# A vision tower in fp32: ScalarE copies eight of ten batches of turned probabilities instead of six, the first zeroes run as 32 narrow products, and calls are put in another order

## The diff under test

Three things change. The first zeroes are 32 products of 16 columns instead of 3 of 256. Of a half's ten batches of turned probabilities VectorE copies two (5 and 9) and ScalarE eight, where VectorE copied four. And calls change places in the lists of all four engines: on TensorE around the flips, contexts and the turning of the combine weights, on ScalarE in nearly all of the attention (among others, the high parts of experts 1 and 2 are made later, and the load of the Exp table comes after four score copies), on GpSimd the low part of expert 0. Small moves in VectorE's list are left out below.

```diff
@@ -47,7 +47,7 @@
 
 FQ = 4
 NF = -(-L // FQ)
-FLIP_DVE = (3, 5, 7, 9)
+FLIP_DVE = (5, 9)
 FLIP_ACT = tuple(n for n in range(NF) if n not in FLIP_DVE)
 
 NV = 3
@@ -58,7 +58,7 @@
 RS = 128
 RST = 500
 
-WARM_UP, TAIL_FILL = 3, 4
+WARM_UP, TAIL_FILL = 32, 4
 
 NE = NSH + E
 RING = 4
@@ -378,10 +378,10 @@
                 if s == MC - 1:
                     mm.then_inc(qk_done, 1)
 
-            def keep_clock(count, bank):
+            def keep_clock(count, bank, columns=256):
 
                 for _ in range(count):
-                    nc.tensor.matmul(ps[:, bank, 0:256], idle[:, 0:128], idle[:, :], start=True, stop=True)
+                    nc.tensor.matmul(ps[:, bank, 0:columns], idle[:, 0:128], idle[:, 0:columns], start=True, stop=True)
 
             def embed(t, c):
                 if t or c == 0:
@@ -594,7 +594,7 @@
                 mm.then_inc(row_done, 1)
 
             pe.wait_ge(idle_ready, 1)
-            keep_clock(WARM_UP, 0)
+            keep_clock(WARM_UP, 0, 16)
             embed(0, 0)
             embed(0, 1)
             embed(0, 2)
@@ -634,35 +634,35 @@
             scores(1, 1)
             flip(0, 0)
             flip(0, 1)
+            flip(0, 2)
             scores(1, 2)
-            flip(0, 2)
             flip(0, 3)
             values(1, 0)
             turn(1, 0)
             flip(0, 4)
             flip(0, 5)
             turn(1, 1)
+            turn(1, 2)
             flip(0, 6)
-            turn(1, 2)
+            values(1, 1)
             flip(0, 7)
             flip(0, 8)
-            values(1, 1)
+            turn(1, 3)
             flip(0, 9)
-            turn(1, 3)
-            context(0, 0)
-            context(0, 1)
             flip(1, 0)
             flip(1, 1)
+            context(0, 0)
             flip(1, 2)
             flip(1, 3)
-            project(0)
+            context(0, 1)
             flip(1, 4)
             flip(1, 5)
+            project(0)
             flip(1, 6)
             flip(1, 7)
-            mean(1, 0)
             flip(1, 8)
             flip(1, 9)
+            mean(1, 0)
             context(1, 0)
             variance(1, 0)
             context(1, 1)
@@ -683,9 +683,9 @@
             gate_up(3, 3, 0, 1, 2)
             gate_up(0, 0, 1, 0, 3)
             gate_up(1, 1, 1, 1, 4)
+            gate_up(2, 2, 1, 0, 5)
+            turn_combine()
             down(1, 1, 1, 0)
-            turn_combine()
-            gate_up(2, 2, 1, 0, 5)
             down(2, 0, 2, 1, start=True)
             first_row()
             gate_up(3, 3, 1, 1, None)
@@ -991,9 +991,9 @@
             softmax_top(0, 0)
             softmax_top(0, 1)
             softmax_bottom(0, 0)
-            softmax_bottom(0, 1)
             score_copy(1, 0, 0)
             score_copy(1, 0, 1)
+            softmax_bottom(0, 1)
             softmax_top(0, 2)
             score_copy(1, 1, 0)
             score_copy(1, 1, 1)
@@ -1001,26 +1001,22 @@
             softmax_bottom(0, 2)
             score_copy(1, 2, 0)
             score_copy(1, 2, 1)
-            flip_copy(0, 3)
             softmax_bottom(0, 3)
             softmax_top(1, 0)
             flip_copy(0, 5)
+            softmax_bottom(1, 0)
             softmax_top(1, 1)
-            flip_copy(0, 7)
-            softmax_bottom(1, 0)
+            softmax_top(1, 2)
             flip_copy(0, 9)
             softmax_bottom(1, 1)
-            softmax_top(1, 2)
+            softmax_bottom(1, 2)
+            softmax_top(1, 3)
             context_add(0, 0)
-            softmax_bottom(1, 2)
             context_add(0, 1)
-            softmax_top(1, 3)
-            flip_copy(1, 3)
             softmax_bottom(1, 3)
+            flip_copy(1, 5)
             residual(0)
-            flip_copy(1, 5)
             feature_pairs(1, 0)
-            flip_copy(1, 7)
             flip_copy(1, 9)
             centre(1, 0)
             deviation(1, 0)
@@ -1224,66 +1220,70 @@
             root(0, 0)
             split_high(0, 0)
             copy_rst(0)
-            split_high(1, 1)
-            split_high(2, 2)
             squares(0, 1)
             root(0, 1)
+            spread_odd(0)
             spread_even(0)
-            spread_odd(0)
-            load_table(1, ACT.Exp)
             copy_rst(1)
             score_copy(0, 0, 0)
             score_copy(0, 0, 1)
             score_copy(0, 1, 0)
             score_copy(0, 1, 1)
+            load_table(1, ACT.Exp)
             score_copy(0, 2, 0)
             score_copy(0, 2, 1)
+            spread_odd(1)
+            value_copy(0, 0)
+            distance_scores(0, 0)
             spread_even(1)
-            spread_odd(1)
-            distance_scores(0, 0)
             distance_scores(0, 1)
-            value_copy(0, 0)
             value_copy(0, 1)
             exponent(0, 0)
+            split_high(1, 1)
+            distance_scores(0, 2)
             exponent(0, 1)
-            distance_scores(0, 2)
             score_copy(1, 0, 0)
             score_copy(1, 0, 1)
             distance_scores(0, 3)
             score_copy(1, 1, 0)
+            flip_copy(0, 0)
             score_copy(1, 1, 1)
-            flip_copy(0, 0)
             flip_copy(0, 1)
+            exponent(0, 2)
+            split_high(2, 2)
             score_copy(1, 2, 0)
-            exponent(0, 2)
+            flip_copy(0, 2)
             score_copy(1, 2, 1)
             exponent(0, 3)
-            flip_copy(0, 2)
+            flip_copy(0, 3)
+            distance_scores(1, 0)
             value_copy(1, 0)
-            distance_scores(1, 0)
             flip_copy(0, 4)
+            exponent(1, 0)
             distance_scores(1, 1)
-            exponent(1, 0)
             flip_copy(0, 6)
+            distance_scores(1, 2)
+            flip_copy(0, 7)
+            flip_copy(0, 8)
             exponent(1, 1)
-            flip_copy(0, 8)
             value_copy(1, 1)
-            distance_scores(1, 2)
+            flip_copy(1, 0)
+            flip_copy(1, 1)
+            exponent(1, 2)
             distance_scores(1, 3)
             context_half(0, 0)
-            exponent(1, 2)
+            flip_copy(1, 2)
+            flip_copy(1, 3)
             context_half(0, 1)
-            flip_copy(1, 0)
-            flip_copy(1, 1)
-            flip_copy(1, 2)
             exponent(1, 3)
             load_table(2, ACT.Sqrt)
             flip_copy(1, 4)
             flip_copy(1, 6)
+            flip_copy(1, 7)
             flip_copy(1, 8)
             squares(1, 0)
+            context_half(1, 0)
             root(1, 0)
-            context_half(1, 0)
             context_half(1, 1)
             split_x(0)
             squares(1, 1)
@@ -1300,14 +1300,14 @@
             silu(4, 0, 3)
             silu(5, 1, 4)
             act_high(2, 2)
+            silu(6, 0, 5)
             combine_copy()
-            silu(6, 0, 5)
+            act_high(3, 3)
             split_high(RING, 0, 3)
-            act_high(3, 3)
             first_row()
-            silu(7, 1, 6)
             act_high(4, 0, 1)
             act_high(5, 1, 2)
+            silu(7, 1, 6)
 
             def expert(n, slot, last):
                 if not last:
@@ -1370,7 +1370,6 @@
                 nc.gpsimd.tensor_tensor(wlo[:, n, :], wst[:, n, :], whi[:, n, :].bitcast(F32),
                                         ALU.subtract).then_inc(wlo_ready, 1)
 
-            split_low(0)
             zero_probabilities()
             sine(0, 0)
             sine(0, 1)
@@ -1383,6 +1382,7 @@
             probabilities(1, 0)
             probabilities(1, 1)
             probabilities(1, 2)
+            split_low(0)
             probabilities(1, 3)
             split_low(1)
             split_low(2)
```

More of the change, by code:

```diff
@@ L614, in _ @@
             query_key(0, 0, 1)
+            query_key(0, 1, 0)
             mean(0, 1)
-            query_key(0, 1, 0)
             query_key(0, 1, 1)
@@ L967, in _ @@
             embed(1)
+            tables(0)
             feature_pairs(0, 1)
-            tables(0)
             shuffle(0, 0)
@@ L980, in _ @@
             score_copy(0, 0, 1)
+            shuffle(1, 0)
             cosine(1, 0)
-            shuffle(1, 0)
             score_copy(0, 1, 0)
@@ L1043, in _ @@
             gate_times_up(3, 1, 3)
+            gate_times_up(4, 0, 0, 1)
             route_weights()
-            gate_times_up(4, 0, 0, 1)
             gate_times_up(5, 1, 1, 2)
@@ L1049, in _ @@
             act_low(4, 0, 1)
+            gate_times_up(7, 1, 1, 4)
             act_low(5, 1, 2)
-            gate_times_up(7, 1, 1, 4)
             def expert(n, slot, last):
```

## What the kernel has to compute

```python
h = concat([class_token, patches(x) @ W.T + b]) + pos_embedding         # 16 x 37 x 256
n = layernorm(h)
q, k, v = rope(n @ w_q.T), rope(n @ w_k.T), n @ w_v.T                     # 16 heads of 16
rel = rel_emb[clip(pos[None, :] - pos[:, None], -32, 32) + 32]
scores = einsum('bhqd,bhkd->bhqk', q / 4, k) + einsum('bhqd,qkd->bhqk', q / 4, rel)
attn = softmax(where(causal, scores, -1e18))
ctx = einsum('bhqk,bhkd->bhqd', attn, v) + einsum('bhqk,qkd->bhqd', attn, rel)
h = h + ctx @ w_o.T
n = layernorm(h)
s = sigmoid(n @ gate_w.T)
combine = top 8 of 32 experts, in the 4 best of 8 groups, weights normalised, times 2.5
routed = sum over experts of (silu(n @ w_gate.T) * (n @ w_up.T) * combine) @ w_down.T
h = h + routed + (silu(n @ sh_gate.T) * (n @ sh_up.T)) @ sh_down.T
```

## The kernel as it stood

| what | value |
|---|---|
| measured, median of 3 runs | 250.99 us (250.73 to 251.48) |
| the profiled execution's own time, and its span | 251.92 us, 250.1 us |
| PE, PEld busy | 240.8 us (96%), 225.1 us (90%) |
| DVE, ACT, POOL busy | 145.9 us (58%), 121.8 us (49%), 91.9 us (37%) |
| PE in the chain that ended last | 88% of the span |
| PE busy from 11.20 to 26.00 us | 14.80 of 14.80 us |
| PE busy from 95.00 to 250.00 us | 152.08 of 155.00 us |
| copy of a full batch of turned probabilities (74x512) | 0.58 us on ACT, 0.68 us on DVE |

### Its profile

One profiled execution on the slowest core, in us unless ns is written; L12 is line 12 of the kernel. 1 busy time (PEld: TensorE's weight loads), 2 busy tenths in 40 slices (PEclk: granted clock), 3 DMA queues, 4 the chain that ended last, 5 costly groups with the idle time before them and its releaser, 6 DMA issues.

```text
span 250.1 us, 6430 instructions
## 1 busy us (share of the span) xinstructions
PE 240.8 (96%) x2149; PEld 225.1 (90%) x2149; DVE 145.9 (58%) x324; ACT 121.8 (49%) x255; POOL 91.9 (37%) x106
## 2 busy tenths in 40 slices
PE   7999998999799999999999999999999999999995
PEld 5877677987678999999999999999999999999994
DVE  1837899888363945655544645554464545456435
ACT  4223777767426546545345444534544453445430
POOL 1327252435405436533324243333424333342431
DMA  6970001212200006855535534444465455442002
GB/s 246 355 278 25 22 26 42 54 39 81 66 3 0 3 13 205 281 150 149 157 114 142 186 115 130 164 154 111 148 161 137 129 151 166 111 153 56 1 0 97
DMA packets 13907, 28.91 MB, mean 116 GB/s; under 512 B 1519, under 2 KB 4131, under 8 KB 13891
## 3 DMA queue, kind: packets, MB, share of 16 engines
q1 hardware_dynamic: 13459, 27.87, 36.4%
q10 hardware_dynamic: 432, 0.84, 0.9%
HBM read 27.33 MB, written 0.68 MB: 112 GB/s over the span
## 4 chain that ended last, share of the span: by engine, by line
PE 88%; DVE 4%; DMA 2%; issue 2%; ACT 1%; SPq 0%; DVEq 0%
PE ps L547 43%; PE ps L563 22%; PE ps L473 3%; PE ps L493 2%; PE ps L393 2%; DMA em<-emb 2%; PE ps L456 2%; PE ps L439 2%; PE ps L506 2%; PE ps L375 2%; PE ps L427 1%; PE ps L361 1%; DVE turned L808 1%; PE ps L575 1%; PE ps L337 1%
## 5 line engine op out<-in xcount | busy, mean ns | idle before, releaser
L1404 POOL TENSOR_TENSOR ac<-gu,cb 128x296 f32<-128x296 f32 x68 | 58.9, 868 | 98.5 <-DVE gu L887 98.5
L547 PE MATMUL ps<-xhi,whi 128*128 128x296 f32 x264 | 78.8, 298 | 0.1
L547 PE MATMUL ps<-xlo,whi 128*128 128x296 f32 x264 | 78.7, 298 | 0.0
L547 PE MATMUL ps<-xhi,wlo 128*128 128x296 f32 x264 | 78.6, 298 | 0.0
L887 DVE TENSOR_TENSOR gu<-sg,ps 128x296 f32<-128x296 f32 x68 | 31.2, 459 | 47.4 <-ACT sg L1196 44.4
L1196 ACT ACTIVATE sg<-ps 128x296 f32<-128x296 f32 x66 | 27.6, 418 | 53.4 <-PE ps L547 49.7
L547 PEld LDWEIGHTS ps<-xhi,whi 128*128 128x128 f32 x264 | 49.6, 188 | 0.7 <-issue 0.7
L547 PEld LDWEIGHTS ps<-xlo,whi 128*128 128x128 f32 x264 | 49.7, 188 | 0.0
L547 PEld LDWEIGHTS ps<-xhi,wlo 128*128 128x128 f32 x264 | 49.6, 188 | 0.0
L880 DVE TENSOR_TENSOR wlo<-wst,whi 128x768 fp32r<-128x768 f32 x30 | 28.7, 958 | 25.9 <-ACT whi L1184 25.9
L1184 ACT CAST whi<-wst 128x768 fp32r<-128x768 f32 x34 | 28.3, 836 | 26.2 <-PE ps L563 26.2
(11 more groups left out here) (122 smaller groups left out, 278.0 us busy)
## 6 DMA issues: line engine op xcount, KB each, us to landing
wst<-wexp SPq DMA_DIRECT2D x34, 384.0 KB, 4.0
cb<-combine SPq DMA_DIRECT2D x31, 296.0 KB, 3.7
wat<-wattn SPq DMA_DIRECT2D x4, 256.0 KB, 6.5
em<-emb SPq DMA_DIRECT2D x6, 144.0 KB, 6.1
em<-emb ACTq DMA_DIRECT2D x3, 272.0 KB, 4.7
em<-emb SPq DMA_DIRECT2D x3, 272.0 KB, 4.4
ve<-rel_v SPq DMA_DIRECT2D x1, 666.0 KB
out<-oT SPq DMA_DIRECT2D x4, 148.0 KB, 1.9
```

The costliest lines, as they stand in the source:

```text
L547: mm = nc.tensor.matmul(ps[:, 2 * pair + mat, 0:TH], w[:, slot, a:a + 128], x[:, m, half(t)], start=(k == 0), stop=(k == 3 * MC - 1))
L1404: nc.gpsimd.tensor_tensor(ac[:, r, :], gu[:, r if place is None else place, :], cb[:, slot, half(t)], ALU.mult).then_inc(act_ready, 1)
```

## Timing with the edit

Run time went up by 4.3%.

The changed kernel takes 261.79 us (median of 4 runs, 261.18 to 262.05) against 250.86 us (median of 4 runs, 250.71 to 251.48): a ratio of 1.0427 with a 95% interval of 1.0402 to 1.0453, so 10.9 us slower. The forecast was 255.1 us with a range up to 260.5 us.

What follows compares the result with a forecast made beforehand. TensorE was taken to bound the kernel at its start, where the change acts. To 251.0 us came 5.1 us for the later embedding, less 1.0 us credited to order and lighter VectorE: 255.1 us, range 252.3 to 260.5 us.

Steps and rivals of the forecast that it cites:

- narrow products cost their weight loads: TensorE's first zeroes: 32 narrow products are 64 loads of 128x128 weights, 0.24 us each at half speed, 0.12 us at full speed.
- the clock rises near 6 us through the zeroes: TensorE's start: about 20 loads at half speed between 1.2 and 6 us, the other 44 take 5.3 us, zeroes end near 11.3 us.
- the far side: Start: clock stays low through the narrow zeroes, 64 loads of 0.24 us end near 16.6 us, embedding begins slow, 261 us or more.
- the delay is passed on whole: After the first half's embedding, 5.1 us later: TensorE has no gap to 26 us, so the delay reaches the expert loop whole.
- The credit of 1.0 us for order and copies: Attention: 1.0 us off for new order and lighter VectorE, against TensorE waits of 1.1 us for VectorE and 0.5 us for ScalarE.
- The strongest way to not slower: Start: 16-column products load at 0.06 us a record, zeroes end near 5 us, 249.8 us; chances: faster 0.09, within 0.3% 0.04.

## Review

### Why the prediction had the direction and missed the size

**Main cause.** The 32 narrow zero products hold TensorE with their weight loads for 13.7 us, until 14.88 us, while the first patches wait for it from about 4.5 us on. Each product has two records, each record loads 128 columns of weights, and a record takes 0.214 us at 1.2 GHz though only 16 columns of data follow. With the same products on weights of 16 columns the zeroes took 1.9 us, the first half's embedding (the patch products) ended at 11.21 us instead of 22.17 us, and the kernel took 250.85 us where the changed one takes 261.79 us. With only the 32 narrow products put into the kernel before, it took 261.20 us, against 251.45 us for four executions of the kernel before at full clock on that chip. Of the 10.98 us by which the embedding ends later, 10.4 us are the later start of the patch products; the rest is that the embedding takes 7.29 us where it took 6.74 us.

**That narrow products cost their weight loads: right.** The prediction took 64 loads from the logit products, 32 columns of data behind 128 columns of weights. The trace has 0.214 us a record at 1.2 GHz, where the prediction had 0.24 us, so this term was somewhat too high and hid a part of the miss below. The Trainium skill, "TensorE: Matmul & The Clock Gate", section "LDWEIGHTS (loading the stationary operand)", lets the time of a weight load go with its columns. By that rule 16 columns cost an eighth of 128, and the traces agree: 1.78 us for 64 loads of 16 columns is 0.028 us each, against 0.214 us.

**That the clock rises near 6 us through the zeroes: wrong, and the step that failed.** TensorE's clock has two levels, 1.2 and 2.4 GHz, and the forecast took it, without a row for it, that narrow zeroes raise it too. It let 20 loads run at half speed and 44 at full speed and ended the zeroes at 11.3 us. All 64 ran at half speed, and they ended at 14.88 us: 3.6 us more. The patch products behind them then ran at half speed too, 0.24 us apart up to 19.6 us, so the embedding took 7.3 us and not 5.0 us: 2.3 us more. The two make up the difference between the delay forecast (5.1 us) and the one found (10.98 us). With 32 products of 256 columns the clock was up before the patches came: first patch products at 1.13 us for four records against 2.27 us, and an embedding of 4.94 us; there the clock rose at 5.3 us. The prediction did name the case in which the clock stays low and gave it 261 us or more, but took it for the far side and closed its range at 260.5 us.

**That the delay is passed on whole: right.** From the end of the embedding to the next zero products the changed kernel takes 59.25 us, and the kernel before with only the narrow zeroes 58.97 us; from those products to the end both take 178.45 to 178.48 us. No wait behind the start takes any of it up. Only the pause of 1.17 us that the kernel before makes in the second half's context products, and the changed one does not, brings the two profiled spans nearer, to 9.8 us.

**The credit of 1.0 us for order and copies: not found.** With the zeroes put back alone, and the new order and eight copies kept, six executions at full clock have a median of 251.11 us against 251.45 us for four of the kernel before on the same chip, within the spread of both. In the traces without that pause the new order is 0.3 us longer between the embedding and the next zero products (59.25 and 58.97 us). The waits for VectorE's score copies did shrink, 1.1 to 0.2 us, but TensorE then waited 0.6 us for ScalarE's, and at other places for 0.2 us each. So 251.0 + 11.0 = 262.0 us is the sum that was to be made; 261.79 us was measured.

**The strongest way to not slower: wrong.** It was a load at half the price, 0.06 us at either speed, with the zeroes over near 5 us. They took 0.214 us each. Its 249.8 us does not follow from its terms either: 251.0 us less the credit of 1.0 us is 250.0 us.

### What to carry to other kernels

A narrow product that only keeps TensorE busy costs its weight load, so its price goes by the columns of the weights and by the clock it runs at: here all 64 records of the narrow filler ran at the low clock, so price such a filler at that clock to its end, and let it end before the data arrive. A busy engine is not proof that its clock will rise: price the case in which it stays low as a likely case, with the real work behind it at half speed too. When two variants of a short order change are compared, look at the granted clock of each execution first, as a lost clock cost 1.7 us in one trace here, while the new order moved the time by some 0.3 us, one way or the other.

### What the runs showed of the hardware that was not expected

- **Busy, and still at half speed.** In the changed kernel TensorE's weight loads are busy 5.10 of 5.10 us between 6.1 and 11.2 us and the spacing stays 0.214 us. The clock rose at 19.6 us, well into the patch products; with the narrow zeroes alone in the kernel before it rose near 18.4 us, with sixteen of them near 12.1 us, with eight near 7.6 us. With 32 wide products it rose at 5.3 us, among the zeroes, and four patch records took 1.13 us from the first on. With the same calls at the start the moment is not the same twice: with three wide products the patches began at half speed in the kernel before (2.22 us for four records) and at full speed in the new order (1.24 us). The Trainium skill, "TensorE: Matmul & The Clock Gate", section "What's actually happening", says that the clock follows how busy the engine has been of late; read as the busy time of the profile's records, this trace does not bear that out. The profile's granted clock reads 1.00 in all of the start, at half speed too: the record of the clock in the changed kernel's trace begins only with the rise, at 19.72 us. Ahead of that the spacing of the records has to be read.
- **A pause in the list of instructions.** The kernel before, the changed one with three wide zero products and the one with eight narrow ones pause 0.98 to 1.17 us in the second half's context products, with nothing to wait for. Five more products ahead move it five products forward; with 16 or 32 zero products it is gone, early or late in time. The Trainium skill, "Runtime: NRT & Kernel Launch", section "Instruction fetch mechanics", says that instructions are brought in by blocks during the run; a pause that moves with the length of the list fits that. The traces do not tie it to the fetch: each has 10 or 11 packets of 16 KB in a queue of kind instruction, and in the three kernels that pause one starts 1.2 to 1.8 us ahead of the pause and is over before it begins, while one at 65.4 us passes without a pause where the zeroes had narrow weights. Why 16 products remove the pause stays open.
- **A clock lost behind the pause.** Behind it the granted clock fell in some executions, to a mean of 0.56 over 3.9 us in one, and eight projection records took 3.92 us instead of 2.23 us. Of the kernels whose profiled execution has no pause, all 26 executions have a mean granted clock of 0.998 or more. The kernel before has 0.993 or less in 18 of its 30 executions beside the experiments. Its profiled execution paused and kept the full clock, with 2.23 us for those eight records. That the pause brings the fall is likely from this, and was not tried by itself.
